# Load order, engine orders, sharing of work and PSUM banks drawn anew in an attention and int8 feed-forward kernel

**Profiler page.** One profiled execution on the slowest core, in us unless ns is written; L12 is line 12 of the kernel. 1 busy time (PEld: TensorE's weight loads), 2 busy tenths in 40 slices (PEclk: granted clock), 3 DMA queues, 4 the chain that ended last, 5 costly groups with the idle time before them and its releaser, 6 DMA issues.

```text
span 131.4 us, 3036 instructions; the slowest of 8 cores (127.2 to 131.4 us)
## 1 busy us (share of the span) xinstructions
PE 112.4 (86%) x866; PEld 76.2 (58%) x868; DVE 95.6 (73%) x199; ACT 66.2 (50%) x118; POOL 31.5 (24%) x45
## 2 busy tenths in 40 slices
PE   5859999439999999948799999999999999998600
PEld 5835788227877787727234544446777876754300
DVE  3063998329789899954782058989899999899960
ACT  0725964078661123272604967890472696966100
POOL 3000530033049100000000000010306485468630
PEclk9999999986999999995559999999999999999985
DMA  3989999941000900029860000000000000022463
GB/s 87 227 243 291 291 327 296 334 174 61 0 0 17 290 17 0 5 23 350 165 266 2 0 5 0 0 7 0 0 5 2 0 2 0 0 80 85 184 219 101
DMA packets 7050, 13.66 MB, mean 104 GB/s; under 512 B 746, under 2 KB 1002, under 8 KB 7028
## 3 DMA queue, kind: packets, MB, share of 16 engines
q1 hardware_dynamic: 7028, 13.39, 32.9%
HBM read 11.29 MB, written 2.11 MB: 102 GB/s over the span
## 4 chain that ended last, share of the span: by engine, by line
PE 64%; DMA 10%; SPq 9%; issue 6%; ACT 3%; DVE 2%; POOL 1%; DVEq 1%; ACTq 0%; POOLq 0%
DMA x_raw<-in_xT 10%; PE banks L232 10%; PE banks L233 9%; PE banks L234 9%; SPq L324 7%; PE banks L1251 7%; PE banks L1264 7%; PE banks L1212 3%; PE banks L1236 3%; PE banks L1161 3%; PE banks L1163 2%; PE banks L1162 2%; ACT pr L555 2%; PE banks L1240 2%; PE banks L1242 2%
## 5 line engine op out<-in xcount | busy, mean ns | idle before, releaser
L808 DVE TENSOR_REDUCE mx<-banks 128x8 f32<-128x1024 f32 x16 | 19.2, 1221 | 5.7 <-PE banks L1212 5.6
L555 ACT ACTIVATE pr<-banks 128x1024 f32<-128x1024 f32 x16 | 15.6, 1023 | 10.9 <-PE banks L1242 10.7
L484 POOL TENSOR_TENSOR O_lo<-ou,O_hi 128x256 fp32r<-128x256 f32 x7 | 5.3, 763 | 45.6 <-ACT O_hi L568 45.6
L232 PE MATMUL banks<-wo_hi,O_hi 128*128 128x512 f32 x32 | 13.4, 418 | 0.2 <-POOL O_lo L484 0.2
L233 PE MATMUL banks<-wo_lo,O_hi 128*128 128x512 f32 x32 | 12.7, 396 | 0.0
L234 PE MATMUL banks<-wo_hi,O_lo 128*128 128x512 f32 x32 | 12.7, 396 | 0.0
L232 PE MATMUL banks<-x_hi,wq_hi 128*128 128x512 f32 x16 | 7.3, 453 | 4.1 <-ACT left_first L515 4.1
L1251 PE MATMUL banks<-pr,v 128*32 128x512 f32 x64 | 10.0, 702 | 0.8 <-ACT pr L555 0.8
L1264 PE MATMUL banks<-pr,sums_at 128*32 128x256 f32 x128 | 9.4, 415 | 0.0
L800 DVE TENSOR_TENSOR q_lo<-banks,q_hi 128x512 fp32r<-128x512 f32 x8 | 5.4, 684 | 5.4 <-ACT q_hi L539 5.4
L498 POOL TENSOR_TENSOR xr<-xm,xr 128x512 f32<-128x512 f32 x6 | 8.2, 1387 | 3.0 <-DVE xm L887 3.0
(11 more groups left out here) (139 smaller groups left out, 272.6 us busy)
## 6 DMA issues: line engine op xcount, KB each, us to landing
x_raw<-in_xT SPq DMA_DIRECT2D x8, 256.0 KB, 8.4
xr<-in_x SPq DMA_DIRECT2D x2, 1024.0 KB, 9.4
out<-xr SPq DMA_DIRECT2D x7, 256.0 KB, 2.4
wq_raw<-in_L_cond_Wq SPq DMA_DIRECT2D x4, 256.0 KB, 7.1
wk_raw<-in_L_cond_Wk SPq DMA_DIRECT2D x4, 256.0 KB, 8.2
wv_raw<-in_L_cond_Wv SPq DMA_DIRECT2D x4, 256.0 KB, 12.8
wo_raw<-in_L_cond_Wo SPq DMA_DIRECT2D x1, 1024.0 KB, 13.0
gain_shift<-mod_rows SPq DMA_DIRECT2D x2, 512.0 KB, 6.1
```

What stands on the lines that cost most here:

```text
L232: nc.tensor.matmul(out_ap, lhs_hi(k), rhs_hi(k), start=(k == 0), stop=False)
L555: nc.scalar.activation(pr[:, (n4(b, g) - 1) % 2, heads, :], two_banks("SC", b, g, pair), ACT.Exp, scale=SCALE).then_inc(ex_done, 1)
L808: nc.vector.reduce_max(columns[:, heads, :, c], two_banks("MX", b, c, pair).rearrange("p r (t k) -> p r t k", k=P), AX.X).then_inc(mx_red[ ...
```

**Timings so far.**

| what | value |
|---|---|
| time, median of 3 runs | 132.83 us (132.28 to 133.44) |
| the profiled execution's own time | 133.06 us |
| its span, slowest core (all cores) | 131.4 us (127.2 to 131.4) |
| mean granted TensorE clock, all cores | 0.932 to 0.953 |
| TensorE matmul busy | 112.4 us, 86% |
| VectorE busy | 95.6 us, 73% |
| ScalarE busy | 66.2 us, 50% |
| GpSimd busy | 31.5 us, 24% |
| HBM read, written | 11.29 MB, 2.11 MB |

**Task.**

```python
q, k, v = proj(Wq), proj(Wk), proj(Wv)            # x @ W.T, by head
scores = einsum('bhsd,bhtd->bhst', q, k) * D ** -0.5
scores = where(mask, -inf, scores)                # mask is one row of valid keys, repeated
out = einsum('bhst,bhtd->bhsd', softmax(scores), v) -> (B, S, E) @ Wo.T
xn = out / sqrt(mean(out * out) + EPS) * rms_scale
shift, sc = split(silu(conditioning) @ Wc.T + bc)
xn = xn * (1 + sc) + shift
# feed-forward with int8 operands, row scales of xn and column scales of rhs
result = x + (round(xn / s_row) @ round(rhs / s_col)) * s_row * s_col
```

**Patch.** The loads, the five engine lists, the sharing tables and the banks are all rewritten; no operation changes its shape, and the work is the same. What the prediction speaks of, cut from the diff:

```diff
 # SyncE: the loads
+                load("wq", 0)
                 load("x0", 0)
-                load("wq", 0)
-                load_small()
-                load_mask()
                 load("x0", 1)
                 load("wq", 1)
+                load_mask()
+                load("wq", 2)
                 load("x0", 2)
-                load("wq", 2)
-                load("wk", 0)
                 load("wq", 3)
                 load("x0", 3)
+                load("x1", 0)
+                load("wk", 0)
+                load("wk", 2)
                 load("wk", 1)
-                load("wk", 2)
-                load("x1", 0)
+                load("wk", 3)
                 load("x1", 1)
-                load("wk", 3)
+                load("wv", 2)
                 load("x1", 2)
+                load("x1", 3)
+                load_small()
+                load("wv", 3)
                 load("wv", 1)
+                load("wv", 0)
                 load_wo()
-                load("x1", 3)
-                load("wv", 3)
-                load("wv", 2)
-                load("wv", 0)
+                load_rhs()
                 store_mod()
+                load_residual(1)
+                load_residual(0)
                 load_gains(0)
-                load_rhs()
-                load_residual(0)
                 load_gains(1)
-                load_residual(1)
...
 # TensorE, from the keys to the first values
                 first_keys(3)
+                keys(1)
+                key_rows(0)
                 queries(1, 0)
-                key_rows(0)
-                queries(1, 1)
                 max_scores(0, 0)
-                keys(1)
-                max_scores(0, 1)
-                queries(1, 2)
-                max_scores(0, 2)
                 first_values(0)
-                first_values(1)
                 first_values(2)
                 key_rows(1)
+                first_values(1)
+                max_scores(0, 1)
+                queries(1, 1)
+                max_scores(0, 2)
+                queries(1, 2)
+                first_values(3)
                 max_scores(0, 3)
-                first_values(3)
                 queries(1, 3)
+                maxima_rows(0)
                 max_scores(1, 0)
-                maxima_rows(0)
                 values(1)
+                max_scores(1, 1)
                 scores(0, 0)
-                max_scores(1, 1)
+                mod_products()
+                rhs_turn(0)
+                rhs_scale_rows()
                 scores(0, 1)
                 max_scores(1, 2)
+                denominators(0, 0)
+                max_scores(1, 3)
                 weigh_values(0, 0)
-                max_scores(1, 3)
-                denominators(0, 0)
...
 # the low parts of the attention outputs
 OL = {
-    "dve": ((0, 0, 1), (0, 0, 0), (0, 0, 3), (0, 0, 2), (0, 1, 2), (0, 1, 3), (1, 0, 1), (1, 0, 0), (1, 0, 3),),
-    "pool": ((0, 1, 0), (0, 1, 1), (1, 0, 2), (1, 1, 0), (1, 1, 1), (1, 1, 2), (1, 1, 3),),
+    "dve": ((0, 0, 0), (0, 0, 3), (0, 0, 2), (0, 1, 0), (0, 1, 3), (1, 0, 1), (1, 1, 0),),
+    "pool": ((0, 1, 1), (0, 0, 1), (0, 1, 2), (1, 0, 2), (1, 0, 0), (1, 0, 3), (1, 1, 3), (1, 1, 2), (1, 1, 1),),
 }
```

More of the change, by code:

```diff
@@ L17 @@
 LO = {
[3 rows of a table removed]
[3 rows of a table added]
 }
 OC = {
-    "act": ((0, 0), (1, 0), (1, 3),),
-    "dve": ((0, 1), (0, 2), (0, 3), (1, 1), (1, 2),),
+    "act": ((0, 1), (1, 3), (1, 2),),
+    "dve": ((0, 0), (0, 2), (0, 3), (1, 0), (1, 1),),
 }
 OL = {
-    "dve": ((0, 0, 1), (0, 0, 0), (0, 0, 3), (0, 0, 2), (0, 1, 2), (0, 1, 3), (1, 0, 1), (1, 0, 0), (1, 0, 3),),
-    "pool": ((0, 1, 0), (0, 1, 1), (1, 0, 2), (1, 1, 0), (1, 1, 1), (1, 1, 2), (1, 1, 3),),
+    "dve": ((0, 0, 0), (0, 0, 3), (0, 0, 2), (0, 1, 0), (0, 1, 3), (1, 0, 1), (1, 1, 0),),
+    "pool": ((0, 1, 1), (0, 0, 1), (0, 1, 2), (1, 0, 2), (1, 0, 0), (1, 0, 3), (1, 1, 3), (1, 1, 2), (1, 1, 1),),
 }
 QZ = {
-    "act": ((0, 0), (0, 1), (0, 2), (1, 0), (0, 3), (1, 1), (1, 2), (1, 3),),
+    "act": ((0, 0), (0, 1), (0, 2), (0, 3), (1, 0), (1, 1), (1, 2), (1, 3),),
 }
 QC = {
-    "act": ((0, 1), (0, 0), (0, 3), (1, 0), (1, 1), (1, 2), (1, 3),),
-    "dve": ((0, 2),),
+    "act": ((0, 0), (0, 2), (0, 3), (1, 0), (1, 1), (1, 2), (1, 3),),
+    "dve": ((0, 1),),
 }
 RES = {
-    "dve": ((1, 1), (1, 3),),
-    "pool": ((0, 0), (0, 1), (0, 2), (0, 3), (1, 0), (1, 2),),
+    "dve": ((0, 2), (1, 0), (1, 3),),
+    "pool": ((0, 0), (0, 1), (0, 3), (1, 1), (1, 2),),
 }
 RQZ = {
-    "act": ((0,), (3,),),
-    "dve": ((1,), (2,),),
+    "act": ((0,), (1,), (3,),),
+    "dve": ((2,),),
 }
 RC = {
-    "act": ((2,), (1,), (0,), (3,),),
+    "act": ((3,),),
+    "dve": ((0,), (2,), (1,),),
 }
 BANKS = (
[22 rows of a table removed]
[22 rows of a table added]
 )
@@ L438, in gpsimd @@
                 constants()
-                split_lo("wq", 2)
                 zeroes()
+                split_lo("wk", 3)
                 split_lo("x1", 3)
-                split_lo("wv", 0)
+                split_lo("wv", 2)
+                split_lo("wv", 1)
+                split_lo("wv", 3)
+                split_lo("wo", 1)
                 split_lo("wo", 2)
-                split_lo("wv", 2)
-                split_lo("wv", 3)
+                split_lo("wo", 0)
                 split_lo("wo", 3)
-                output_low(0, 1, 0)
+                output_low(0, 1, 1)
+                output_low(0, 0, 1)
+                output_low(0, 1, 2)
                 inverse_norm(0, 0)
-                output_low(0, 1, 1)
+                output_low(1, 0, 2)
+                output_low(1, 0, 0)
                 inverse_norm(0, 1)
-                output_low(1, 0, 2)
+                output_low(1, 0, 3)
                 inverse_norm(0, 2)
                 inverse_norm(0, 3)
-                output_low(1, 1, 0)
+                output_low(1, 1, 3)
+                inverse_norm(1, 0)
+                output_low(1, 1, 2)
                 output_low(1, 1, 1)
-                output_low(1, 1, 2)
-                inverse_norm(1, 0)
                 inverse_norm(1, 1)
-                output_low(1, 1, 3)
                 inverse_norm(1, 2)
+                inverse_norm(1, 3)
                 add_residual(0, 0)
-                inverse_norm(1, 3)
                 add_residual(0, 1)
-                add_residual(0, 2)
                 add_residual(0, 3)
-                add_residual(1, 0)
+                add_residual(1, 1)
                 add_residual(1, 2)
@@ L616, in scalar @@
                 split_hi("x0", 3)
+                split_hi("wk", 0)
+                split_hi("x1", 0)
                 split_hi("wk", 1)
                 split_hi("wk", 2)
-                split_hi("x1", 0)
+                split_hi("wk", 3)
                 split_hi("x1", 1)
-                split_hi("wk", 3)
+                query_high(0, 0)
+                query_high(0, 1)
                 split_hi("x1", 2)
+                query_high(0, 2)
                 split_hi("x1", 3)
+                query_high(0, 3)
@@ L624, in scalar @@
+                keys_high(0)
+                mod_exp()
+                split_hi("wv", 0)
+                split_hi("wv", 1)
+                key_rows_high(0)
+                split_hi("wv", 2)
+                keys_high(1)
                 keys_left()
[L625 to L628, removed]
+                first_activation()
                 split_hi("wo", 0)
-                split_hi("wv", 0)
-                query_high(0, 3)
+                query_high(1, 0)
@@ L632, in scalar @@
+                query_high(1, 1)
+                split_hi("wv", 3)
                 split_hi("wo", 1)
[L633 to L637, removed]
+                value_copy(0)
                 split_hi("wo", 2)
-                split_hi("wv", 3)
                 split_hi("wo", 3)
-                keys_high(1)
                 query_high(1, 2)
                 key_rows_high(1)
-                value_copy(0)
@@ L645, in scalar @@
                 query_high(1, 3)
                 copy_maxima(0)
+                rhs_quantize(0)
                 value_copy(1)
+                rhs_quantize(1)
+                rhs_quantize(3)
                 exponentials(0, 0, 0)
                 exponentials(0, 0, 1)
+                rhs_scale_copy()
                 exponentials(0, 1, 0)
                 exponentials(0, 1, 1)
-                rhs_quantize(0)
-                output_copy(0, 0)
                 exponentials(0, 2, 0)
                 exponentials(0, 2, 1)
-                rhs_quantize(3)
@@ L657, in scalar @@
-                copy_maxima(1)
+                output_copy(0, 1)
                 exponentials(0, 3, 0)
                 exponentials(0, 3, 1)
+                copy_maxima(1)
                 exponentials(1, 0, 0)
@@ L674, in scalar @@
                 output_high(0, 1, 1)
+                output_copy(1, 3)
                 output_high(0, 1, 2)
+                output_high(0, 1, 3)
+                output_copy(1, 2)
                 square(0, 0)
```

(229 more changed lines are left out.)

57 lines of the change are left out of this document (8 added, 49 removed), and 48 rows, old and new, of tables (BANKS, LO).

**Predicted.** TensorE sets the pace, so its stands and half clock were summed: 11.5 us gained, about 4 us taken back, 132.8 - 7.5 = 125.3 us, between 121.0 and 131.0 us.

**Outcome.** The kernel now needs 4.8% less time.

The kernel after takes 126.5 us (median of 4 runs, 125.59 to 126.9) against 132.72 us before: 6.2 us less, a ratio of 0.9517 with a 95% interval of 0.9449 to 0.9584. The spans of the cores fall from 127.2 to 131.4 us down to 121.5 to 124.8 us, and their mean granted clock rises from between 0.932 and 0.953 to between 0.979 and 0.994. A ratio leaves out runs in which the chip was in a slower state, and the medians given with it don't, so the two can differ by some tenths of a microsecond.

The account below looks back on a forecast made before the run.

Parts of the forecast that it names:

- the two places of the gain: TensorE's gaps before batch 1's first query product and before the second scores, together worth 11.5 us before deductions.
- First stand: Before batch 1's first query product: 4.1 us wait for x1's last chunk, 0.8 us clock; 1 us taken back.
- Second stand and half clock: Ahead of second scores: 2.0 us wait for exponentials, then 4.6 us lost clock; up to 6.6 us, 1 us back.
- The late low part: First output product needs a low part GpSimd makes late, while VectorE is nearly full: 2 us taken back.
- the way to the other side: Late low part and rounded weights each stop TensorE some 3 us, then half clock: 15 us, giving 136 us; chance slower 0.09.
- keeps its chain: The end, from the last output product to the last store, stays as it was; no gain counted.

**Why the prediction was right, and where its sum was off.**

The prediction said 125.3 us, between 121.0 and 131.0 us, and faster; the kernel after takes 126.5 us. Direction and the two places of the gain were right. The terms were not all of the right size.

The main cause of the gain is the order of the loads together with the early engine orders that go with it: 3.7 of the 6.7 us that the mean span of the cores gained are there when the first scores start (54.3 to 50.6 us). Moving nothing but the load of wo behind the last chunk of x1 in the old kernel gave 129.45 us, some 2.6 us less; putting wo and the small inputs back to their old places in the new kernel gave 131.12 us, 4.6 us more than 126.5 us, with the first scores at 54.9 us. That second figure is partly clock: in the session of the experiments the clock was lower early on, and another kernel with the loads and early orders of the kernel after had its first scores at 51.8 us there, 1.2 us later than the kernel after. So about 3 us belong to the loads.

**First stand (predicted 4.9 us, less 1 us).** The prediction took from the slowest core that TensorE waits 4.1 us for the last chunk of x1 and the mask row, and added 0.8 us for the clock behind it. Over the cores the wait was 2.3 to 4.1 us, 3.0 us on average, and four cores then ran at half clock for 3.4 us, which is an estimated 0.8 us on average. The chunk is rounded 5.0 us earlier (26.6 to 21.6 us on average), as estimated. The total of 3.9 us agrees with the measured 3.7 us, but not its parts: 2.3 us come before that stand, in the first queries and keys, since the modulation products are no longer among them and the small inputs no longer stand among their loads. The old kernel with the small inputs and these products moved late had the keys of batch 0 done 2.3 us earlier than with wo alone moved (25.6 to 23.2 us).

Only 1.4 us come behind it, though the stand and its half clock are gone, because new waits of 1.3 us on average have opened: 0.7 to 0.8 us for the row maxima of VectorE on every core, 0.4 to 0.8 us for a low part of x1 on three cores, and 0.3 us ahead of the first scores. One group of row-maxima products (0.67 us) also moved ahead of the first scores. VectorE is nearly full there (9.8 of 10 us busy from 40 to 50 us). How much its order matters was shown by that same old kernel with the small inputs moved late: three small steps ahead of the row maxima made TensorE wait 1.9 to 3.8 us by core, and the time was 133.16 us against 129.45 us with wo alone moved.

**Second stand and half clock (predicted 6.6 us, less 1 us).** Here the mechanism was right and the sum wrong. With the modulation products, the weight turn and the scale rows put back behind the second scores, TensorE stood 2.8 us ahead of these and all eight cores dropped from 2.4 to 1.2 GHz again (132.62 us). The clean test is a pair of kernels made from the old one, with one group of row-maxima products moved ahead of the first scores. With its stands of 1.4 and 1.6 us left open all eight cores dropped (135.03 us); with thirty products that nobody reads put into these stands none did (131.27 us). That pair also gives the price: 3.8 us, of which 3.4 us lie between second scores and first output product (29.9 to 26.5 us). The prediction counted 4.6 us by multiplying the lost share of the clock with its duration. By the same count the kernel with open stands, at half clock for 10.2 us on seven cores and 6.8 us on one, would have lost an estimated 4.9 us instead of 3.4 us; part of that stretch waits for the exponentials at either clock.

But the kernel after gained only 0.9 us there (29.9 to 29.0 us). On two of its cores the clock still fell to half for 3.4 us, and they took 29.8 and 30.1 us; the six others took 28.7 us on average. Why these two dropped, with no stand over 1.0 us around it, stays open. The old order with its stands filled needs 26.5 us, so the new order of the stretch gives some 2.2 us back. The mis-sized step is that the exponentials still pace the first scores and that this costs 1 us: in the new order TensorE waits for exponentials ahead of three more scores and one group of denominators in this stretch, 2.7 us in all, against 1.1 us in the old order with its stands filled. Which of the moves makes these waits was not separated by a run. Two weight turns (0.6 us together) moved into the stretch and the scale rows (0.6 us) out of it, which evens out.

The 2.0 us of the stand itself became 0.6 us, but first to second scores takes 3.9 us as before, as real products now fill it. Their time is gained where they were taken from: in the first queries, behind the second scores and among the output products.

**The late low part (predicted 2 us back, and the way to the other side).** The low part of the outputs that GpSimd makes out of turn didn't hold the first output product: TensorE shows no wait at it and no drop of the clock; its only wait in the output products is 0.3 us at the seventh tile (0.2 us in the kernel before). GpSimd made the low part and the one ahead of it in 1.64 us, by 84.15 us, 0.2 us after the first output product had started at 83.92 us with the parts of the first chunk. The prediction saw a dependence and priced it at 2 us without a row for when it would be ready; it cost nothing. The rival built on it, a time of 136 us, didn't come.

**The end "keeps its chain".** It does: from the last output product to the end 15.8 us before and 15.4 us after. What was missed is the stretch ahead of it. From first to last output product it took 25.6 us and takes 23.9 us, since three weight turns (0.24 us each), one turn of a tile (0.24 us) and one feed-forward product (some 0.8 us) were moved out of it: 1.8 us by these durations, a sum that no run tested by itself. One weight turn now runs in the old stand ahead of the second scores and two among the last exponentials; the other two stand behind the last output product, and the end took no longer for it.

In sum: predicted 3.9 + 5.6 - 2 = 7.5 us; measured on the mean span 3.7 + 0.9 + 1.7 + 0.4 = 6.7 us. The second stand was put 4.7 us too high; the 2 us for the late low part, which cost nothing, and the 2.1 us of the last two terms, which were not in the sum, made up for most of it. That the total came so close is in part luck.

**What to carry to other kernels.**

Price a drop of the clock by an experiment that fills the stand ahead of it with unread products: thirty of them bought 3.8 us here, 3.4 us of it in the stretch behind, where the lost share of the clock times its duration said 4.9 us. Against the untouched old kernel they bought 2.1 us, as the order that they were put into was the worse one. When a list is redrawn, take each stretch's own time at equal clock as the yardstick; otherwise a better clock hides a worse order: here 28.7 us stood against 26.5 us. And weights that are needed late don't belong ahead of the last chunk that a long chain starts from: moving 1 MB of them behind it gave 2.6 us by itself. But the steps that depend on a late load must not be moved to where the fullest engine works, which turned such a gain into 133.16 us.

**What the runs showed of the hardware.**

A third level of the clock. Four kernels of the experiments were profiled in one session, and in all of them the granted clock was 0.81 to 0.84 from 20 to 30 us, also where TensorE had not stood; on two cores of one kernel a drop to half falls into the same window (0.76 and 0.78). ScalarE's rounding of a 128x512 chunk took 0.63 us and VectorE's subtraction 0.68 us as elsewhere. In the kernel after with the modulation products, the weight turn and the scale rows put behind the second scores, core 1 shows 0.81 in every window from 20 to 30 us, and its matmuls of 512 columns followed each other at 0.26 us instead of 0.23 us. Before that it had been busy without a stand since 7 us. The cores of a die went together: 0.81 on cores 0 to 3 and 0.84 on cores 4 to 7 over these 10 us. From 30 to 40 us the same cores show 0.98 to 1.00 again, with TensorE busy for 10.00 of 10 us. In the profiles of before and after, taken in another session, dense stretches show 1.00. With the loads and early orders of the kernel after, the lower level put the keys of batch 0 at 23.6 us instead of 22.7 us.

The Trainium skill, "TensorE: Matmul & The Clock Gate", Part 1, says that a peak-current limit takes a whole die to 13/16 of 2.4 GHz, 1.95 GHz, when three or more of its cores run dense matmuls. 13/16 is 0.8125; the 0.81 over whole windows and on whole dies agrees with it. The same part of the Trainium skill has the limit hold while the load lasts; in the kernel just told of it had ended by 32 us, with TensorE as busy as before. No run here shows what sets it off or ends it, as the same loads ran at 1.00 in the other session.

A subtraction on VectorE that starts beside one on GpSimd takes longer. Timeline of the kernel after:

```profile
18.55 0.68 DVE L483 TENSOR_TENSOR wk_lo<-wk_raw,wk_hi 128x512 fp32r<-128x512 f32 x1
...
18.83 1.55 POOL L483 TENSOR_TENSOR wk_lo<-wk_raw,wk_hi 128x512 fp32r<-128x512 f32 x1 [15.78 <-ACT wk_hi L510]
...
19.15 1.78 DVE L483 TENSOR_TENSOR x_lo<-x_raw,x_hi 128x512 fp32r<-128x512 f32 x1
```

The low part of an x1 chunk takes 1.78 us on VectorE where the one before it took 0.68 us; it started 0.32 us after GpSimd's own subtraction and ended 0.55 us after GpSimd's end. So it seems to have waited for GpSimd rather than to have run slowly. A second one does the same at 22.6 us (1.77 us) and is what TensorE's wait of 0.8 us for x_lo ends on. Subtractions with one input in PSUM keep their 0.68 us beside GpSimd, as the low parts of the queries and keys at 28.4 and 29.0 us do. The Trainium skill, "SBUF — State Buffer", "SBUF: two separate sides", says that the two engines share a port pair, and that when VectorE has two inputs in SBUF and GpSimd reads SBUF too, the one that starts first keeps the pair for its whole instruction and the other waits; the trace agrees, with 1.78 us against 0.68 us. Sharing the splits with GpSimd therefore isn't free for VectorE, which was not in the prediction.
